# A recommendation tower: ids of four tables spread by TensorE, four row buffers, remainders by halves, and a new order behind the lookups

## What was changed

The first four tables' ids (before: two) are spread by TensorE: all fourteen rows of ids are cast into one fp32r tile, and a column of the identity, broadcast, picks one row in each product. The store of the int16 ids is issued by ScalarE behind its first difference instead of ahead of it. The rows of tables 0 to 3 are all asked for ahead of the wait on that store, in four buffers instead of three. VectorE makes each remainder in two halves, each behind its half's comparisons, instead of one whole one behind the first half's. The third tile's first turn leaves the lookups, and the turns, bottom products and the l3 products of tiles 1 and 2 have new places in the order. The output's third and fourth stores are one. Two warm-up products fewer follow the spreading.

```diff
--- before.py
+++ after.py
@@ -64,17 +64,18 @@
 LOOK = 4
 
 WARM_UP = 3
-WARM_ON = 4
+WARM_ON = 2
 OH_RING = 4
 
 PARTS = 2
 PART = B // PARTS
 HL_RING = 2
-RAW_RING = 3
-
-
-
-FIRST = 2
+STORES = ((0, 1), (1, 2), (2, TILES))
+RAW_RING = 4
+
+
+
+FIRST = 4
 FAR_RING = 3
 
 
@@ -104,7 +105,7 @@
 
     order = []
 
-    behind = {1: (0, 0), 3: (0, 1), 4: (0, 2), 6: (1, 0), 7: (1, 1), 9: (1, 2), 10: (2, 0)}
+    behind = {2: (0, 0), 3: (0, 1), 4: (0, 2), 6: (1, 0), 7: (1, 1), 9: (1, 2)}
     order += [("compare", 0, 0)]
     for j in range(NL - 2):
         order += [("compare", j + 1, 0), ("look", j, 0)]
@@ -112,19 +113,20 @@
             order.append(("turn", *behind[j]))
 
 
-    order += [("compare", NL - 1, 0), ("part", NL - 2, 0), ("part", NL - 2, 1), ("turn", 2, 1),
-              ("part", NL - 1, 0), ("part", NL - 1, 1), ("turn", 2, 2), ("bottom", 0, 0), ("bottom", 0, 1),
+    order += [("compare", NL - 1, 0), ("part", NL - 2, 0), ("part", NL - 2, 1), ("part", NL - 1, 0), ("part", NL - 1, 1),
+              ("turn", 2, 0), ("turn", 2, 1),
               ("gram", 0, 0), ("part", NL - 2, 2), ("gram", 0, 1), ("part", NL - 2, 3),
-              ("gram", 0, 2), ("part", NL - 1, 2), ("gram", 0, 3), ("part", NL - 1, 3), ("turn", 3, 0), ("turn", 3, 1),
-              ("gram", 1, 0), ("bottom", 1, 0), ("gram", 1, 1), ("pairs", 0, 0), ("gram", 1, 2),
-              ("l1", 0, 0), ("l1", 0, 1), ("gram", 1, 3), ("l1", 0, 2), ("l1", 0, 3), ("turn", 3, 2), ("bottom", 1, 1),
+              ("gram", 0, 2), ("part", NL - 1, 2), ("turn", 2, 2), ("gram", 0, 3), ("part", NL - 1, 3),
+              ("turn", 3, 0), ("bottom", 0, 0), ("bottom", 0, 1), ("gram", 1, 0), ("turn", 3, 1), ("bottom", 1, 0),
+              ("gram", 1, 1), ("pairs", 0, 0), ("gram", 1, 2), ("l1", 0, 0), ("l1", 0, 1), ("gram", 1, 3),
+              ("l1", 0, 2), ("l1", 0, 3), ("turn", 3, 2), ("bottom", 1, 1),
               ("gram", 2, 0), ("l2", 0, 0), ("gram", 2, 1), ("l2", 0, 1), ("pairs", 1, 0), ("bottom", 2, 0),
               ("gram", 2, 2), ("l1", 1, 0), ("l1", 1, 1), ("gram", 2, 3), ("l1", 1, 2), ("l1", 1, 3), ("bottom", 2, 1),
               ("gram", 3, 0), ("l2", 1, 0), ("gram", 3, 1), ("pairs", 2, 0), ("l2", 1, 1), ("l3", 0, 0),
               ("gram", 3, 2), ("l1", 2, 0), ("l1", 2, 1), ("gram", 3, 3), ("l1", 2, 2), ("l1", 2, 3),
-              ("bottom", 3, 0), ("bottom", 3, 1), ("l3", 1, 0), ("l2", 2, 0), ("l2", 2, 1), ("pairs", 3, 0),
-              ("l3", 2, 0), ("l1", 3, 0), ("l1", 3, 1), ("l1", 3, 2), ("l1", 3, 3), ("l2", 3, 0), ("l2", 3, 1),
-              ("l3", 3, 0)]
+              ("bottom", 3, 0), ("bottom", 3, 1), ("l2", 2, 0), ("l2", 2, 1), ("pairs", 3, 0), ("l3", 1, 0),
+              ("l1", 3, 0), ("l1", 3, 1), ("l1", 3, 2), ("l1", 3, 3), ("l2", 3, 0), ("l2", 3, 1),
+              ("l3", 2, 0), ("l3", 3, 0)]
     return order
 
 
@@ -145,9 +147,19 @@
     return GPS + (n + 1) % TOP
 
 
+def look_bank(j):
+
+    return (j - NL + 2) % LOOK
+
+
+def spread_bank(j):
+
+    return LOOK + j if j < 2 else look_bank(j)
+
+
 def part_bank(j, samples):
 
-    return (j + 2 * samples) % LOOK
+    return look_bank(j) + 2 * samples
 
 
 def paired(j):
@@ -171,7 +183,9 @@
 
 
         with (nc.sbuf_tensor("ids_b", [128, NL - FIRST, B], I16) as ids_b, nc.sbuf_tensor("far", [KP, FAR_RING, B], F32) as far,
-              nc.sbuf_tensor("away", [KP, B], F32) as away, nc.sbuf_tensor("idt_h", [NL, B], I16) as idt_h):
+              nc.sbuf_tensor("away", [KP, B], F32) as away, nc.sbuf_tensor("idt_h", [NL, B], I16) as idt_h,
+              nc.sbuf_tensor("idt_i", [NL, B], I32) as idt_i, nc.sbuf_tensor("idt", [128, B], F32R) as idt,
+              nc.sbuf_tensor("pick", [128, FIRST], F32R) as pick):
             pass
         gram = sb("gram", [128, 2, NF, U])
         pairs = sb("pairs", [128, NF - 1 + DELTAS, QP])
@@ -180,10 +194,6 @@
         h2 = sb("h2", [128, 2, M2, LANES])
         z = sb("z", [128, NF * DELTAS])
         y = sb("y", [1, B])
-        first_i = sb("first_i", [1, FIRST * B], I32)
-        first_f = sb("first_f", [128, FIRST * B], F32R)
-        ones = sb("ones", [128, 128], F32R)
-        idt_i = sb("idt_i", [NL, B], I32)
         ids_sb = sb("ids_sb", [128, TILES * TABLES], I32)
         bot = sb("bot", [128, B])
         rows = sb("rows", [128, TILES, NG, D])
@@ -221,11 +231,11 @@
         hi_ready = sem("hi_ready")
         lo_ready = sem("lo_ready")
         idb_in = [sem(f"idb_in{k}") for k in range((NL - FIRST) // 2)]
-        first_in = sem("first_in")
         idt_in = sem("idt_in")
+        idt_zero = sem("idt_zero")
         idt_ready = sem("idt_ready")
         idt_stored = sem("idt_stored")
-        first_zero = sem("first_zero")
+        pick_ready = sem("pick_ready")
         first_ready = sem("first_ready")
         ids_spread = sem("ids_spread")
         far_ready = sem("far_ready")
@@ -269,22 +279,21 @@
                              ids_16[FIRST + 2 * k:FIRST + 2 * k + 2, :].rearrange("j b -> (j b)").unsqueeze(0)
                              .broadcast_to([128, 2 * B])).then_inc(idb_in[k], 16)
 
-            sp.dma_start(first_i[:], ids_t[0:FIRST, :].rearrange("j b -> (j b)").unsqueeze(0)).then_inc(first_in, 16)
             sp.dma_start(idt_i[:], ids_t).then_inc(idt_in, 16)
             load_rows(0, 0, chunks(0) // 2, first_raw_in)
             load_rows(0, chunks(0) // 2, chunks(0), raw_in[0])
             load_rows(1, 0, chunks(1), raw_in[1])
+            load_rows(2, 0, chunks(2), raw_in[2])
+            load_rows(3, 0, chunks(3), raw_in[3])
             sp.wait_ge(idt_stored, 16)
             load_ids(0)
-            load_rows(2, 0, chunks(2), raw_in[2])
-            load_ids(1)
             for j in range(RAW_RING, NL):
 
                 sp.wait_ge(lo_ready, 2 * (j - RAW_RING + 1))
                 load_rows(j, 0, chunks(j), raw_in[j % RAW_RING])
 
-                if j % 2 and (j + 1) // 2 < len(idb_in):
-                    load_ids((j + 1) // 2)
+                if j % 2 and (j - 3) // 2 < len(idb_in):
+                    load_ids((j - 3) // 2)
                 if j == NL // 2 - 2:
                     sp.dma_start(bot[:], bottom).then_inc(bot_in, 16)
             sp.dma_start(w1b[:], w1[ZC * ZK:, :]).then_inc(w1b_in, 16)
@@ -293,11 +302,12 @@
             sp.dma_start(w3_sb[:], w3).then_inc(w_in, 16)
             sp.dma_start(b1_sb[:], b1).then_inc(w_in, 16)
             sp.dma_start(b2_sb[:], b2).then_inc(w_in, 16)
-            for t in range(TILES):
-                sp.wait_ge(y_ready, t + 1)
-                sp.dma_start(out[t * LANES:(t + 1) * LANES, :].rearrange("b o -> o b"),
-                             y[:, t * LANES:(t + 1) * LANES]).then_inc(out_done, 16)
-            sp.wait_ge(out_done, 16 * TILES)
+
+            for a, b in STORES:
+                sp.wait_ge(y_ready, b)
+                sp.dma_start(out[a * LANES:b * LANES, :].rearrange("b o -> o b"),
+                             y[:, a * LANES:b * LANES]).then_inc(out_done, 16)
+            sp.wait_ge(out_done, 16 * len(STORES))
 
         @block.gpsimd
         def _(pool):
@@ -335,7 +345,7 @@
             def difference(j):
                 if j < FIRST:
                     act.wait_ge(ids_spread, j + 1)
-                    of = acc[0:KP, LOOK + j, :]
+                    of = acc[0:KP, spread_bank(j), :]
                 else:
                     act.wait_ge(idb_in[(j - FIRST) // 2], 16)
                     of = ids_b[0:KP, j - FIRST, :]
@@ -350,14 +360,14 @@
 
             act.wait_ge(row_ready, 1)
             nc.scalar.activation(scrap[:], neg_row[:, 0:1], ACT.Abs)
-            act.wait_ge(idt_ready, 1)
-            act.dma_start(ids_16, idt_h[:]).then_inc(idt_stored, 16)
 
             for step, t, part in ORDER:
                 if step == "compare":
                     if t == 0:
 
                         difference(0)
+                        act.wait_ge(idt_ready, 1)
+                        act.dma_start(ids_16, idt_h[:]).then_inc(idt_stored, 16)
                         split(0, 0)
                         difference(1)
                         split(0, 1)
@@ -375,13 +385,13 @@
                             act.wait_ge(oh_used, n - OH_RING + 1)
                         nc.scalar.activation(onehot[:, n % OH_RING, 0, :], away[:], ACT.Relu,
                                              bias=1.0, scale=-1.0).then_inc(oh_act, 1)
-                    if FIRST <= t + 1 < NL:
+                    if 0 < t < NL - 1:
                         difference(t + 1)
                 elif step == "look":
                     if t + HL_RING < NL:
                         split(t + HL_RING)
                     if paired(t):
-                        first, b = slot_of(t - 1), (t - 1) % LOOK
+                        first, b = slot_of(t - 1), look_bank(t - 1)
                         act.wait_ge(oh_used, 2 * (t + 1))
                         nc.scalar.copy(emb[:, :, :, first:first + 2],
```

(35 more changed lines are left out.)

## The program it belongs to

```python
e = jnp.stack([tbl_0[ids[:, 0]], ..., tbl_25[ids[:, 25]]], axis=1)
all_emb = jnp.concatenate([bottom_output[:, None, :], e], axis=1)   # 512 x 27 x 128
gram = jnp.einsum('bfd,bgd->bfg', all_emb, all_emb)
z = gram[:, _TRIU_I, _TRIU_J].reshape(512, -1)                      # pairs above the diagonal
h = jnp.concatenate([z, r_bottom_output], axis=1)
h = jnp.maximum(h @ W_top1 + b_top1, 0.0)    # 479 x 512
h = jnp.maximum(h @ W_top2 + b_top2, 0.0)    # 512 x 256
y = h @ W_top3                               # 256 x 1
```

## Baseline

| what | value |
|---|---|
| median of 3 runs | 121.53 us |
| profiled execution | 120.72 us |
| its span | 118.7 us |
| TensorE matmul busy | 108.4 us (91%) |
| VectorE busy | 73.7 us (62%) |
| ScalarE busy | 58.9 us (50%) |
| GpSimd busy | 56.5 us (48%) |
| TensorE clock granted | 1.00 in every stretch |
| DMA moved | 14.50 MB, mean 122 GB/s |

### Profiler output for the unedited kernel

The page is one execution under the profiler, slowest core; times in us unless marked ns, Lnnn a source line. Parts: engine busy times, 40 slices in busy tenths (PEclk is TensorE's granted clock), DMA queues, the critical chain, the costliest instruction groups (busy, mean ns, idle before and its releaser), DMA issues.

```text
span 118.7 us, 3692 instructions
## 1 busy us (share of the span) xinstructions
PE 108.4 (91%) x1584; PEld 91.0 (77%) x1584; DVE 73.7 (62%) x154; ACT 58.9 (50%) x95; POOL 56.5 (48%) x55
## 2 busy tenths in 40 slices
PE   4989979599999999999999799885999999999991
PEld 4866646388888888688888799774999998988880
DVE  6599858999999999699999200550280091073001
ACT  5641255958598539939786213054236225233430
POOL 2777777777787778777777775000000000000000
PEclk9999999999999999999999999999999999999999
DMA  2949999999999998849892112000000000000000
GB/s 59 290 113 195 263 231 256 226 308 220 231 234 222 241 206 204 227 88 267 271 267 54 44 50 65 7 6 6 6 0 6 6 6 0 6 6 0 0 0 3
DMA packets 6547, 14.50 MB, mean 122 GB/s; under 512 B 1969, under 2 KB 2499, under 8 KB 6532
## 3 DMA queue, kind: packets, MB, share of 16 engines
q1 hardware_dynamic: 4824, 11.06, 37.3%
q0 software_dynamic: 1536, 3.15, 11.0%
q10 hardware_dynamic: 172, 0.07, 0.2%
HBM read 14.26 MB, written 0.02 MB: 120 GB/s over the span
## 4 chain that ended last, share of the span: by engine, by line
PE 66%; DMA 11%; ACT 8%; DVE 6%; issue 5%; SPq 2%; ACTq 0%; DVEq 0%
PE acc L573 25%; PE acc L668 10%; PE acc L634 9%; DMA raw<-tbl 8%; PE ring L678 7%; PE acc L599 5%; PE ring L611 3%; DMA ids<-idt_h 3%; PE acc L659 3%; DVE onehot L483 3%; ACT emb L386 2%; PE ring L688 2%; ACT onehot L376 1%; SPq L264 1%; DVE lo L470 1%
## 5 line engine op out<-in xcount | busy, mean ns | idle before, releaser
L315 POOL DMA_INDIRECT rows<-tbl,ids_sb x48 | 55.8, 1162 | 16.0 <-issue 14.3
L483 DVE TENSOR_SCALAR onehot<-far 125x512 fp32r<-125x512 f32 x116 | 42.1, 430 | 2.4 <-ACT far L346 2.3
L573 PE MATMUL acc<-onehot,hi 125*128 125x512 f32 x102 | 29.1, 406 | 3.0 <-ACT onehot L376 1.6
L573 PE MATMUL acc<-onehot,lo 125*128 125x512 f32 x102 | 27.4, 393 | 0.1
L573 PEld LDWEIGHTS acc<-onehot,hi 125*128 125x128 f32 x102 | 18.5, 190 | 8.8 <-ACT onehot L376 2.5
L332 ACT CAST hi<-raw 125x1024 fp32r<-125x1024 f32 (+1 forms) x13 | 14.5, 1118 | 16.6 <-DMA raw<-tbl 7.6
L573 PEld LDWEIGHTS acc<-onehot,lo 125*128 125x128 f32 x102 | 19.0, 188 | 4.8 <-DVE lo L470 0.9
L496 DVE COPY gram<-acc 128x432 f32<-128x432 f32 x4 | 3.6, 909 | 28.6 <-PE acc L634 28.6
L470 DVE TENSOR_TENSOR lo<-raw,hi 125x1024 fp32r<-125x1024 f32 (+2 forms) x15 | 18.2, 1213 | 2.1 <-issue 2.1
L634 PE MATMUL acc<-emb 128*27 128x27 f32 x1024 | 12.5, 192 | 1.7 <-issue 1.7
L634 PEld LDWEIGHTS acc<-emb 128*27 128x27 f32 x1024 | 10.5, 104 | 3.9 <-issue 1.9
(11 more groups left out here) (41 smaller groups left out, 76.6 us busy)
## 6 DMA issues: line engine op xcount, KB each, us to landing
raw<-tbl SPq DMA_DIRECT2D x9, 448.0 KB
raw<-tbl SPq DMA_DIRECT2D x4, 560.0 KB
ids_b<-ids SPq DMA_DIRECT2D x6, 256.0 KB, 7.6
rows<-tbl,ids_sb POOLq DMA_INDIRECT x48, 6.3
w1z<-w SPq DMA_DIRECT2D x1, 702.0 KB
w_sb<-w SPq DMA_DIRECT2D x1, 512.0 KB
raw<-tbl SPq DMA_DIRECT2D x9, 52.0 KB
raw<-tbl SPq DMA_DIRECT2D x2, 224.0 KB
```

What stands on the lines that cost most here:

```text
L315: nc.gpsimd.indirect_dma_start(out=rows[:, t, slot, :], out_offset=None, in_=tables[table], in_offset=bass.IndirectOffsetOnAxis(ap=ids_sb[ ...
L483: ins = nc.vector.tensor_scalar(onehot[:, n % OH_RING, k, :], far[:, t % FAR_RING, :], float(c), None, ALU.is_equal)
L573: mm = nc.tensor.matmul(acc[:, t % LOOK, :], part_of[:, t % HL_RING, c * D:(c + 1) * D], onehot[:, n % OH_RING, k, :], start=(half == 0 an ...
```

## Timing with the edit

Change in run time: -3.7%.

The changed kernel takes 116.75 us (median of 4 runs, 116.46 to 117.29) beside 121.48 us (121.16 to 121.7) of the kernel before; the ratio is 0.9625, 95% interval 0.9568 to 0.9681. That is 4.7 us less; 1.9 to 2.2 us were forecast, and the range began at 117.7 us.

What follows compares the result with a forecast made beforehand. VectorE was taken to set the pace until 66 us, then TensorE; 2.14 + 0.4 + 0.5 + 0.5 - 0.8 - 0.9 gave about 1.9 us, so 119.6, lowered to 119.3 us, 8 times in 10 between 117.7 and 120.9.

Steps and rivals of the forecast that it cites:

- the stage behind the lookups: TensorE's work after the lookups: 0.9 us lost to two moved turns, about 0.5 us won by a moved product.
- a VectorE gap of 0.93 us: VectorE's idle time before a later comparison: laid to ScalarE's order of work there, expected to stay.
- The lookups' own term: VectorE-paced part: 2.14 us from two gaps, 0.4 from the start, 0.5 from the last half, less 0.8 for halving.
- VectorE's gaps before the remainders of tables 2 and 3: VectorE's waits for table rows, 1.73 and 0.41 us: asking for four tables at once removes both, 2.14 us.
- Halved remainders: VectorE's remainders: 0.06 us more a table, 0.8 us over 13; the last half gives 0.5 us back.
- The start: ScalarE's first difference: the ids' store no longer stands ahead of it, some 0.4 us earlier by estimate.
- The stall feared for table 4: Table 4's comparison: stalls 3 us or more if ids queued behind 2.2 MB of rows land after about 21 us; time 122.5.
- Two turns moved into TensorE's dense stage: Behind the lookups: two turns of the third tile, 0.44 us each, move there; 0.9 us lost.
- A product of the last layer moved into a wait: In the tail: one 0.60 us product leaves the chain for a wait near the end; about 0.5 us won.

Runs made afterwards that it cites:

- the early part alone: Kernel before plus four spread tables, early rows in four buffers, later store issue, two warm-up products fewer; old order, whole remainders, four output stores: 118.63 us, ratio 0.9815.

## Afterwards

### Why the prediction was wrong in size and right in direction

The main cause of the measured outcome is that the rows and the ids of tables 2 and 3 now arrive before VectorE wants them. With these rows put back behind the ids' store the kernel took 119.17 us instead of 116.75, with a gap of 2.34 us at VectorE; with only two tables' ids spread by TensorE it took 120.48 us, with a gap of 3.44 us. In the two traces the lookups end 2.9 us earlier, of the 3.7 us by which the last result is earlier. The forecast of 119.3 us, with a range from 117.7 us, had this mechanism. It failed in three steps: it had the stage behind the lookups 0.4 us longer, and it came out 0.8 us shorter; it kept a VectorE gap of 0.93 us that went; and it took one execution's full TensorE clock for all. The lookups' own term came near, 2.24 us against 2.88, partly because misses offset each other.

**VectorE's gaps before the remainders of tables 2 and 3, 1.73 and 0.41 us, would go.** They did. They had cost a little more than their idle time: without its idle time, VectorE took 58.2 us from first to last comparison in the kernel before and 57.7 us in the new kernel with whole remainders, the same work. Of this 0.5 us, 0.34 is in nine comparisons behind table 3's remainder (3.54 against 3.20 us).

**A gap of 0.93 us before a later comparison, that of table 10, "stays", being ScalarE's order of work.** This failed: it is gone. It ended with ScalarE's difference for that table, and ScalarE was late because it had waited for TensorE, 5 us earlier. ScalarE's timeline in the kernel before:

```profile
44.11 1.27 ACT L332 CAST hi<-raw 125x1280 fp32r<-125x1280 f32 x1 [1.94 <-PE acc L573]
```

From 23.27 us to here the chain of waits has TensorE in work without a break, behind the late rows of table 3. With the early rows and ids alone ScalarE's same step began at 40.82 us, 3.3 us earlier, while VectorE was only 2.9 us earlier at the gap. Four variants size it: 0 us in the new kernel, 0.50 us in it with whole remainders, 0.49 us with the early rows and ids alone, and 0.37 us with late rows and halved remainders, 33 us behind the table that was late. So about half of it (0.93 to 0.49 us) was a late echo of the rows, and the other half went with the halved remainders: with whole ones VectorE was ready for table 10 at 45.98 us and the difference at 46.45; with halves VectorE came at 47.01 and the difference had been ready at 46.73.

**Halved remainders cost 0.8 us and give back 0.5.** The gift is right, 0.54 us; the cost was mis-sized. It is about 1.4 us: without idle time VectorE took 58.56 us from first to last comparison with halves and 57.72 with whole remainders, 0.84 us net of the gift. A table of 1000 rows took 4.07 us instead of 3.92, 0.15 us more and not 0.06: the forecast counted the remainder's own time, and the comparisons, now in two groups, take longer too. Even with the 0.5 us gap that halving spares, the lookups ended 0.4 us later with it (63.27 against 62.87 us). It has a use at the other end, told below. The kernel's times, 117.66 us with whole remainders against 116.75 and 117.07, are not told apart.

**The start would be 0.4 us earlier.** Mis-sized: 4.71 against 4.87 us, 0.16 us. With the store out of its way ScalarE's first difference waits for TensorE's product of the ids, which ended at 3.97 us.

These terms add up to what was measured: 0.16 from the start, 3.07 from the three gaps, 0.5 from what they had cost besides, 0.54 from the last half, less 1.4 for halving, is 2.9 us.

**The stall feared for table 4, whose ids are asked for behind 2.2 MB of rows, did not come:** ScalarE took these ids at 18.15 us without waiting, and VectorE had no gap.

**Two turns moved into TensorE's dense stage would cost 0.9 us.** The turns stand ahead of a gap in TensorE's issue that ends at a time of its own: at 78.28 us with either order, 1.74 us long with the old one and 0.79 with the new. In the new kernel's second trace the third tile's first layer ended 39.4 us behind the last comparison, as with the old order: the turns cost nothing. In its first trace it was 40.0 us, with small pauses marked "issue" in later products.

**A product of the last layer moved into a wait would give 0.5 us.** It did. From the end of the third tile's first layer to the start of the fourth's it took 3.80 us instead of 4.52; behind that, 6.49 instead of 6.33, as the last product can no longer be half done in the wait: about 0.56 us net against the old order.

**Together, the stage behind the lookups was forecast 0.4 us longer.** This failed most: from the last comparison to the last y it went from 51.1 to 50.3 us, 0.8 us shorter. Yet the order is not the cause: with the old order and all else new the stage took 50.2 us and the kernel 117.02 us, which the runs do not tell from the new one's time. Two pauses account for 0.8 us between the kernel before and that one, and the forecast had neither. The first is in the fourth tile's products, which took 1.08 us with a pause of 0.23 us near 104 us and 0.67 us without; it comes and goes between kernels. The second stands before VectorE's last addition (the second layer's bias). The chain of waits in the kernel before, then in the new kernel with the old order:

```profile
115.70 0.42 issue
116.12 0.36 DVE h L517
```

```profile
112.28 0.05 issue
112.33 0.36 DVE h L524
```

This 0.4 us goes with whole remainders: all five traces that have them show 0.42 us there. With that alone changed in the new kernel, VectorE's idle time ahead of the addition was 7.47 us with whole remainders and 7.12 with halves. Why, no row shows.

**Nothing was said of TensorE's clock.** The profile of before showed it at 1.00 throughout, and I took that execution for all. Two more traces of the same kernel had it at 0.50 in the dense stage for about 3 us, behind an issue gap of 1.7 and 2.0 us. In one of them the products behind the gap begin within 0.01 us of the first trace's, and the end is 1.2 us later. Both traces of the new kernel have 1.00 there, behind a gap of 0.79 us. Of 18 executions of the kernel before, 8 had a mean clock of 0.986; of 10 of the new kernel none was under 1.00. The Trainium skill's "TensorE: Matmul & The Clock Gate", part 1, has TensorE's clock in two states, 1.2 GHz after idleness and 2.4 GHz after sustained work. The traces agree on the two levels, 0.50 and 1.00 granted, and have the lower one only behind idle time of TensorE, the shortest of 1.46 us.

The sum after the fact: 2.9 us by the lookups and 0.8 us by the stage behind them are what the two traces differ by, 3.7 us at the last result. Executions of both kernels at full clock on one chip differ by 3.8 us (medians 120.84 and 117.07), all executions there by 4.1 us. The dips of the kernel before are thus worth some tenths in that comparison, and 1.2 us to an execution that has one in its dense stage. In the first timing, 4.7 us apart, the clock of the kernel before is known for one execution alone; what of its last 0.9 us is the clock stays open.

What also stays open: when the clock falls. The old order in the otherwise new kernel had the 1.74 us gap and kept 1.00, the unchanged kernel had a gap of 1.74 us and fell to 0.50, and the early part alone had 1.46 us and fell. Halves and order, each worth little when taken away alone (117.66 and 117.02 us, with the clock down in none and one of four executions), took the kernel to 118.63 us against 117.07 when taken away together, with the clock down in five of six; the one execution at full clock took 116.84 us. That they keep the clock up together is what these counts suggest; how is not shown.

### What to carry to other kernels

A late transfer can be paid for more than once: here at VectorE, which waited, and again 33 us later, where ScalarE, held up by TensorE, had fallen behind VectorE. So price a gap that an engine "off the path" releases by asking what made that engine late. Price a split of one instruction into two by the time from one round to the next, with its neighbours in it. When loads move ahead of a store in one queue, move whatever else those loads' users need off that store, or its delay replaces theirs. And one profile page shows one execution: where the times of a kernel spread by 5 us and the traced one is near the fast end, compare the granted clock of every execution before pricing small gaps.

### What the runs showed of the hardware

TensorE's clock went to half (granted 0.50, for about 3 us) behind its own idle time in five of the ten traces, in one of them twice. It had been idle for 2.19 and 3.42 us (rows put back behind the store; two tables' ids spread), 1.46 and 2.02 us (first further trace of the kernel before), 1.74 us (second) and 1.46 us (early part alone), and the fall came within about 2 us of its resuming. Idle times of 1.47 us (first trace of the kernel before) and 1.74 us (old order in the new kernel) were followed by no fall, so the length alone does not decide. While VectorE set the pace the lower clock cost little: with the rows put back behind the store the last comparison came 2.84 us late, of which 2.71 us are VectorE's two gaps. In the dense stage it cost 1.2 us.

TensorE has a gap marked "issue" in the middle of the second tile's products, after 48 to 51 of the 64 products of one step, in all ten traces. It ended 14.8 to 15.3 us after VectorE's last comparison (for example 66.15 to 81.26, 63.27 to 78.28, 62.91 to 77.71, 62.87 to 78.21 us), however long it was, 0.79 to 2.02 us. What it waits for no row shows; that it is the loading of instructions is only a guess.
